# Attention and mixture of experts on one core: an expert's number kept in a register, and a reciprocal over one value per row

**Profile.** How to read it: one execution, slowest core, us unless ns; L and a number is a source line. 1 busy time by engine, 2 the same in 40 slices (tenths; PEclk the granted TensorE clock), 3 DMA queues, 4 the chain that set the end, 5 groups by cost and what they waited for, 6 DMA issues and landing times.

```text
span 1282.1 us, 21782 instructions
## 1 busy us (share of the span) xinstructions
PE 1006.7 (79%) x5650; PEld 478.1 (37%) x5651; DVE 783.2 (61%) x1649; ACT 516.4 (40%) x951; POOL 390.2 (30%) x509
## 2 busy tenths in 40 slices
PE   5957798666996669976688788887888888778884
PEld 2412245122452224442145344444344444434441
DVE  2867687776686766858755755445454545454552
ACT  2366434655246461365523243333233333333331
POOL 0035300458004480024720640232223223223232
PEclk9967898788996689966787789999999999999997
DMA  8015470237401476413665797545554655575443
GB/s 310 1 50 180 167 265 1 99 130 253 180 0 52 145 254 211 162 38 125 220 218 183 274 387 231 121 83 133 133 94 87 138 135 122 103 158 105 91 92 42
DMA packets 70674, 185.08 MB, mean 144 GB/s; under 512 B 8416, under 2 KB 9440, under 8 KB 69216
## 3 DMA queue, kind: packets, MB, share of 16 engines
q1 hardware_dynamic: 41760, 121.28, 27.4%
q0 software_dynamic: 17920, 42.65, 16.6%
q10 hardware_dynamic: 10944, 20.59, 5.2%
HBM read 97.93 MB, written 86.56 MB: 144 GB/s over the span
## 4 chain that ended last, share of the span: by engine, by line
PE 49%; DVE 13%; issue 13%; POOL 9%; DMA 8%; ACT 5%; DVEq 2%; ACTq 0%; SPq 0%; POOLq 0%
PE bank L603 16%; PE bank L473 10%; PE bank L628 6%; POOL s_p L863 6%; PE bank L566 5%; PE bank L554 3%; POOL xs_scratch L851 2%; DMA xg<-xs_scratch 2%; PE bank L594 2%; DMA wd<-w_scratch 2%; DMA x1r<-x_scratch 2%; PE bank L490 2%; DVE qkn L1083 2%; PE bank L613 1%; PE bank L540 1%
## 5 line engine op out<-in xcount | busy, mean ns | idle before, releaser
L603 PE MATMUL bank<-arena,xgT 128*128 (+1 forms) x1152 | 286.9, 386 | 36.8 <-issue 19.4
L863 POOL TENSOR_TENSOR s_p<-s_p,c_causal 128x128 f32<-128x128 f32 x256 | 161.8, 659 | 422.5 <-DVE s_p L1135 418.2
L801 ACT ACTIVATE hT<-bank 128x512 f16<-128x512 f16 x96 | 57.3, 597 | 359.8 <-PE bank L613 353.5
L554 PE MATMUL bank<-s_p,vtok 128*32 128x128 f32 (+3 forms) x512 | 120.4, 590 | 98.7 <-POOL s_p L863 51.2
L628 PE MATMUL bank<-wd,hT 128*128 (+1 forms) x576 | 150.3, 400 | 39.3 <-issue 32.0
L603 PEld LDWEIGHTS bank<-arena,xgT 128*128 128x128 f16 x1152 | 110.1, 99 | 168.3 <-issue 82.0
L473 PE MATMUL bank<-arena 128*128 128x512 f32 x384 | 169.3, 599 | 1.6 <-issue 1.6
L1271 DVE TENSOR_TENSOR hh<-sg,bank 128x256 f32<-128x256 f32 x96 | 40.4, 421 | 167.0 <-ACT sg L824 166.7
L758 ACT ACTIVATE arena<-bank 128x512 f32<-128x512 f32 (+3 forms) x256 | 97.7, 436 | 107.5 <-PE bank L540 81.1
L884 POOL DMA_INDIRECT out<-yy,sidx x80 | 125.1, 1564 | 17.3 <-issue 17.3
L880 POOL TENSOR_TENSOR sidx<-xg,zero 128x1 int32<-128x1 int32 x82 | 14.8, 182 | 361.2 <-DVE yy L1316 274.0
(11 more groups left out here) (152 smaller groups left out, 1285.9 us busy)
## 6 DMA issues: line engine op xcount, KB each, us to landing
arena<-w_experts SPq DMA_DIRECT2D x34, 768.0 KB, 6.0
w_scratch<-arena SPq DMA_DIRECT2D x34, 768.0 KB, 4.5
xg<-xs_scratch ACTq DMA_DIRECT2D x76, 264.5 KB, 3.3
arena<-w_scratch SPq DMA_DIRECT2D x17, 1024.0 KB
wd<-w_scratch SPq DMA_DIRECT2D x17, 512.0 KB, 4.8
xin<-x SPq DMA_DIRECT2D x5, 1024.0 KB, 8.2
xs_scratch<-spare SPq DMA_DIRECT2D x16, 264.5 KB, 6.5
arena<-x SPq DMA_DIRECT2D x4, 1024.0 KB, 6.1
```

Of the source, the lines that this page charges most:

```text
L554: mm = pe.matmul(bank[6 + n][r, P * kb:N], w, s_p4[:, (i - 1) % 2, j, 0:N - P * kb], start=(kb == 0), stop=(kb == MB - 1), skip_group_chec ...
L603: mm = pe.matmul(bank[2 + k][:], xgT[:, k, xh * EC + c, :], w, start=(c == 0 and xh + wh == 0), stop=(c == EC - 1 and xh == 1))
L863: pool.tensor_tensor(d, d, C["causal"][:], ALU.mult).then_inc(p4_masked, 1)
```

**Timings so far.**

| What | Value |
|---|---|
| median of 3 runs | 1285.76 us |
| profiled execution, its span | 1283.87 us, 1282.1 us |
| TensorE busy | 1006.7 us (79%) |
| VectorE busy | 783.2 us (61%) |
| ScalarE, GpSimd busy | 516.4 us, 390.2 us |
| 128x512 reciprocal, L1083 | 16 times, 53.6 us |
| 128x32 reciprocal, L1121 | 353 ns each |
| chain that ended last | PE 49%, DVE 13%, issue 13%, POOL 9%, DMA 8%, ACT 5% |

**Computes.**

```python
a = jnp.einsum('bhnd,bhmd->bhnm', q, k) ** degree      # degree 4
if is_causal:
    a = jnp.tril(a)
denom = jnp.sum(a, axis=-1, keepdims=True)
return jnp.einsum('bhnm,bhmd->bhnd', a / denom, v)
...
w, sel = _route(x, gate_weight, expert_bias)           # 4 of 16 experts a token
y = jax.nn.silu(x @ g.T) * (x @ u.T) @ d.T             # each expert
out = out + we[:, None] * y
...
return (out + shared).reshape(B, S, H)
```

**Patch.**

`finish` transposes the denominators in 32x32 blocks, takes the reciprocal of one column a block, and transposes that back, broadcast over the block. On TensorE the expert's number is loaded once a step and handed to the next step's `down`, which works the ring's place out of it; it is loaded once more where a loop body and the tiles behind the loop begin.

```diff
-        rec = qkn[:, 0:N]
+        den_t, rec = qkn[:, 0:N], qkn[:, N:2 * N]
+        inv = sa("inv", [P, N // D])
...
-            def down(t):
+            def expert(t):
+                return None if t.shared() else pe.value_load(expert_id[0:1, bass.ds(t.at(-TB), 1)], min_val=1, max_val=NX)
+
+            def down(t, e):
                 k = t.par
                 if not t.shared():
-                    e = pe.value_load(expert_id[0:1, bass.ds(t.at(-TB), 1)], min_val=1, max_val=NX)
-                    slot = pe.value_load(wd_slot[0:1, bass.ds(t.at(-TB), 1)], min_val=0, max_val=RING - 1)
+                    slot = nc.s_assert_within(e - (e >> 2) * 4, 0, RING - 1, skip_runtime_bounds_check_because="a number less four times its quarter, rounded down")
                 pe.wait_ge(wd_in, 16 if t.shared() else e * 16 + 16)
...
+            held = [None]
+
             def step(t):
...
-                e = None if t.shared() else pe.value_load(expert_id[0:1, bass.ds(t.at(-TB), 1)], min_val=0, max_val=NX)
+                last = expert(t.plus(-1)) if t.lo in (TB + 4, NT - 4) else held[0]
+                e = expert(t)
+                held[0] = e
...
-                    down(t.plus(-1))
+                    down(t.plus(-1), last)
...
-            down(Tile(None, NT - 1))
+            down(Tile(None, NT - 1), held[0])
...
             def finish(b, g):
                 dve.wait_ge(pv_done, b * (NG * MB) + (g * MB + MB))
-                dve.reciprocal(rec, bank[7][:])
+                blocks = lambda a: a.rearrange("p (c i) -> p c i", i=D)
+                dve.transpose(den_t, bank[7][:])
+                dve.drain()
+                dve.reciprocal(inv[:], blocks(den_t)[:, :, 0])
+                dve.drain()
+                dve.transpose(blocks(rec), inv[:].unsqueeze(2).to_broadcast([P, N // D, D]))
                 dve.drain()
                 dve.tensor_tensor(attT[:, g, :], bank[6][:], rec, ALU.mult).then_inc(att_done, 1)
```

**Effect.** New time over old: 0.9717, so faster.

| | before | after |
|---|---|---|
| median of 10 runs each | 1283.92 us | 1247.43 us |
| ratio, 95% interval | | 0.9717 [0.9690, 0.9743] |
| profiled execution, its span | 1283.87 us, 1282.1 us | 1246.2 us, 1244.4 us |
| first gate product of the shared tiles starts at | 681.9 us | 664.3 us |
| first register load of the routed tiles | 781.5 us | 764.0 us |

The kernel is 36.5 us faster. Between the two traces, 17.6 us come from attention and 25.3 us from TensorE's way through the routed tiles; 5.1 us are given back behind the last down product.

A forecast was written before the change was run, and what follows sets the result against it. It took TensorE to be held by VectorE's reciprocal at twelve group ends and by its own register loads ahead of routed down products: 1285.8 - 15 - 17 = 1254 us, with 1233 to 1273 us 8 times in 10.

The forecast's parts named there:

- 15 us from attention: Attention: 18 us less at twelve group ends, counted as 15 us because some meets ScalarE and GpSimd.
- 17 us from the routed tiles: Routed stage: 20 us back in 80 tiles from removed register loads, counted as 17 us because of the scatter's order.
- The group ends: Attention, three of four ends a sequence: 1.8 us replaces the 3.36 us reciprocal, about 1.5 us less at twelve ends.
- the way to the other side: Transposes take 2.1 us each, 14 us more, and scatter order eats the loads' gain: 1300 us; slower by over 1%: 0.03.
- The fourth end is hidden: Attention, fourth group end of each sequence: hidden behind the output projection, so no gain counted there.
- The loads ahead of the down product: Routed stage, TensorE: both loads go, three register operations come; 0.25 of 0.40 us idle a tile back, 20 us.
- the idle ahead of the gate product: Routed stage, TensorE: the load ahead of the gate product stays, and so do its 19.4 us.
- What is given back: Routed stage: faster tiles meet the scatter's order sooner, GpSimd already waiting 46.5 us; 20 us of gain counted as 17.

The follow-up runs named there:

- free scatters: Odd tiles scatter unordered into a second tensor, sum left out, 17 zero writes added: 1295.65 us on the kernel before, 1252.24 us on the changed kernel.

**Why the prediction was right, and which terms were off.**

It forecast 1254 us, faster, with 15 us from attention and 17 us from the routed tiles; the kernel takes 1247.43 us, where it took 1283.92 us. The main cause has two halves, each timed alone: with the short reciprocal alone (at three of four group ends) the kernel took 1270.14 us, with TensorE's held register alone 1262.76 us. Together that is 35 us (13.8 + 21.2 by the medians; 39 by the ratios 0.988 and 0.9819), about the 36.5 us of the whole.

**The group ends: right in mechanism and size.** The argument was that TensorE can't start the next group before VectorE's quotient is there, so what VectorE saves at twelve group ends comes off the time. The 3.36 us reciprocal became a transpose, a 128x16 reciprocal and a second transpose; from the first operation to the end of the product it is 2.60 us and was 4.13 us, 1.53 us less (1.5 forecast). TensorE's wait there fell from 47.4 to 30.5 us over its twelve times, and attention ended 17.6 us earlier in the trace (14.4 and 11.2 us in two other kernels with the same attention); the time with this half alone, 13.8 us less, is near the 15 us counted. That two transposes of 4-byte elements could run at a third of a product's pace was the way to the other side; they took 709 and 711 ns, the product 692.

**The fourth end is hidden: supported, not settled by the time.** With the long reciprocal kept at the fourth end, the shared tiles started at 668.7 us, among the 664.3 to 670.7 us of three kernels that have it short at all four. With it short there too, VectorE's wait for the output projection behind it grew from 31.3 to 36.0 us, so most of what it saved there became waiting.

**The loads ahead of the down product: right cause, gain sized too small.** TensorE's sequencer loaded the expert's number and the ring's place from SBUF ahead of each down product. The forecast took 0.25 us of the 0.40 us of idle a tile as the gain, on the ground that register arithmetic comes in the loads' place and part of the idle stays. Almost nothing stayed: idle for issue fell from 32.0 to 1.6 us, and the idle ahead of the gate product, forecast to stay at 19.4 us, fell to 11.2. The forecast had priced a load at 0.30 us, but with the register operations and the range assertion behind it a load held the sequencer for 0.6 to 0.7 us, while the arithmetic that came took the longest register operation ahead of the down matmuls from 0.06 to 0.21 us. What the load and what the assertion cost apart was not tried. That the loads are the cause is shown by putting one back, the load of the ring's place: 1260.70 us, 13 us more than the changed kernel, and TensorE's way through the routed tiles 472.2 us, between 460.7 with none of the two and 486.0 with both.

**What is given back: sized too small, and put down to the wrong queue.** The forecast let the order in which GpSimd adds tiles to the output (its scatters) take 3 us. The scatters' order does cost more now, but only behind the last tile: from the last down matmul to the end it is 19.7 us (14.6 before), and with scatters that need no order 11.6 us (11.5 before). The larger loss was not foreseen: TensorE's wait for gathered rows grew from 9.8 to 26.6 us. Scatters without order left those 26.6 us as they were. Issuing each row load ahead of ScalarE's copy of the rows before, not behind it, cut the wait to 12.2 us and the time to 1234.68 us. So once TensorE's tile was short enough, a loop set the pace of many tiles: transposes, the start of ScalarE's copy that waits for them, the load issued behind it (3.5 us to landing, median) and the next transposes. The two errors, more gained and more given back, nearly cancelled: 20.2 us net in the routed stage (25.3 less on TensorE's way through the tiles, 5.1 more behind it), 17 forecast. That this sum came so near is luck.

**What to carry to other kernels.**

Register loads from SBUF on the engine that bounds a stage can be work on its path, as here, though they count as idle time in the profile: look for "issue" ahead of its instructions, count the operations that come with a load, and keep a value in a register where the next step needs it again. A reciprocal of repeated values is cheaper taken once a value, if the transposes around it take less than the long reciprocal, and it pays only at the places where the next engine waits. Before speeding up a stage's bounding engine, look for the loop that has the next smallest slack, such as a load issued behind a copy that itself waits for the load before; moving that issue was worth another 12.8 us here (1247.43 to 1234.68).

**What the runs showed of the hardware.**

- Register loads on TensorE's sequencer took 0.30 us (min 296, median 303 ns); with the operations behind it on its line, the next load began 0.6 to 0.7 us after it (789.5 and 790.1 us at the first tile, 1263.2 and 1263.9 us at the last). The Trainium skill, page "DMA: Bandwidth & Descriptors", section "Latency and other measured facts", gives about 600 ns as the floor of a tensor_load and names neither engine nor memory; the loads of this trace are at half of that, and the measurement decides. In the kernel before, the load ahead of the gate product had a median of 515 ns (628 ns with the short reciprocal, 398 ns with free scatters); with none or one load ahead of the down product the loads of the expert's number had 303 and 305 ns. Why was not tried.
- A block transpose of 128x512 4-byte elements took 709 ns from PSUM and 711 ns from a broadcast 128x16 operand, against 692 ns for a product of that size. The Trainium skill, page "Vector Engine (DVE) Microarchitecture Reference", section "The reshape front-end and per-opcode configuration", says that the transpose is pipelined at one element per cycle per lane; the trace has it at the product's pace, 17 and 19 ns longer, and does not show the cycle.
- A reciprocal took 3.35 us over 512 elements a row and 0.25 us over 16, and the same 512 elements as a product 0.69 us, so the reciprocal is 4.8 times the product's time.
- Seventeen writes of zeros that GpSimd issued at the very start (9.27 us of issuing) and then waited for moved the first value product of attention from 81.6 to 92.8 us in the changed kernel.
